# Scores on 77 context keys, both heads of a pair in one matmul with the keys laid apart

## The chip, the cores and the metric

The kernel runs on one core of a Trainium2 chip. The metric is the device time of one launch in microseconds. The engines named here are TensorE (matmuls, PE in the rows, its weight loads PEld), VectorE (DVE), ScalarE (ACT), GpSimd (POOL) and SyncE (SP, which issues transfers).

## The reference, cut to what matters

A decoder of four layers with three blocks each (attention, cross attention, feed forward) works on four batches of 512 tokens with 128 features. After each block stands `x = layernorm(x + block(x))`. Two of the twelve blocks attend with heads of width 64 and have the 77 context tokens among their keys.

```python
# block L0_xattn, 8 heads of 64: keys are the 77 context tokens (with rotary positions) and the 512 tokens themselves
q = (layer_norm(x) @ Wq) * 64 ** -0.5
k = concat([rope(layer_norm(ctx) @ Wk), layer_norm(x) @ Wk]);  v likewise, without rope
# block L3_xattn, 16 heads of 64: keys are the 77 context tokens alone
q = x @ Wq;  k = ctx @ Wk;  v = ctx @ Wv
sim = einsum('bihd,bjhd->bhij', q, k) * 64 ** -0.5
out = softmax(sim) @ v;  out = concat of heads @ Wo (+ bo)
```

## The kernel before

The four batches run as two streams, two batches one after the other in each ("turns"); stream 1 starts 60 planned microseconds behind stream 0. Every stage is a `Program` of Python generators, one per engine, which yield a planned time before each step. `weave` merges the two streams' steps into each engine's queue in order of planned time, so the instructions of one engine run strictly in that order, and a waiting instruction holds the other stream's instructions behind it. Each stream has four PSUM banks of 512 float32 columns and its own set of semaphores.

`attend64` (L904) is the attention with heads of width 64. Both `l0_xattn` (L1075, 8 heads, H//2 = 4 pairs) and `l3_xattn` (L1208, 16 heads, 8 pairs) first project queries and keys, transposed, so that the features lie on the partitions: `qT[:, i, :]` holds the 64 features of head 2i on partitions 0 to 63 and those of head 2i+1 on 64 to 127; `kT` likewise. Queries carry the factor -1/8, so smallest scores are wanted where softmax wants the largest. Then `attend64` has two passes.

The first pass finds each row's smallest score and the sum of the exponentials. Its units stand in `ring`: for each pair the "main" units (512 own keys, `l0_xattn` only: one unit per head and block of 128 rows, eight per pair), then two "tail" units (77 context keys, one per head, with all four row blocks side by side in one bank). Two units are scored in one step of TensorE (L957 to L970); four banks are used in turn, so a step waits until ScalarE has read the units two steps earlier (`scores_read`). VectorE takes the minimum of a unit (L1047 main, L1049 tail), ScalarE takes the exponential with that minimum as bias and sums it (L1011 main, L1014 tail: four activations a unit, one per row block). In `l3_xattn` there are no main units, so the first thing TensorE scores is a tail unit; in `l0_xattn` eight main units come before the first tail.

The tail scores of one head are four matmuls of 64 rows: the stationary operand is a block of 128 queries, the moving one the head's 77 keys.

```python
for jj in range(TJ):
    mm = pe.matmul(tail_scores(u)[:, jj, :], qT[half(h), h // 2, jj * P:(jj + 1) * P], kT[half(h), h // 2, tail_at:NK],
                   start=True, stop=True, tile_position=(64 * (h % 2), 0))
```

VectorE's program of `attend64` begins with waits for the projections, then clears `nm` (L1040, a memset), then follows the plan. Between the passes the logarithm of the sums is taken (L1022), split in three bfloat16 parts and turned by TensorE (L974). The second pass (L984, L986, L995) computes the scores again with the keys on the partitions, exponentiates them (L1032) and multiplies them with the values; `project_out` (L735) applies the last weights.

The steps beside it that are named below: in the projections of `l3_xattn` the keys (L1248), the queries (L1245) and the values (L1250); of the narrow attention with heads of width 8 (`attention8`) L554 (scores, 64 rows, bfloat16), L564 (values), L630 (exponentials on ScalarE) and L669 (causal selection on GpSimd); of `l3_ffn` L2341 (up projection on TensorE), L2369 (tanh on ScalarE) and L2388, L2390 (gating on VectorE). In `l0_xattn` GpSimd has only the two small steps of the norm (L1167, L1169), in `l3_xattn` nothing.

Of the kernel before, what the change touches and what calls it, by code (L numbers as in the profile page):

```python
# [12 lines left out]
ALU = mybir.AluOpType  # L13
# [3 lines left out]
P = 128  # L17
# [239 lines left out]
def half(h):  # L257

    return slice(64 * (h % 2), 64 * (h % 2) + 64)
# [643 lines left out]

def attend64(s, H, qT, kT, tail_at, NK, values, chunks, wo, at, ready, bo=None):  # L904

# [4 lines left out]
    for i in range(PAIRS):  # L910
        if has_main:
            ring += [("main", 2 * i + o, j) for j in range(TJ) for o in range(2)]
        ring += [("tail", 2 * i + o, 0) for o in range(2)]
    D1, D2 = 0.8, 2.1
# [9 lines left out]
    for m in range(PAIRS * NC):  # L924
# [6 lines left out]
    (scores_ready, lows_ready, scores_read, chain, gap_ready, factor_ready, total_ready, log_ready, rows_split, rows_turned, rows_copied, st_ready,  # L931
     exp_done, value_done, pair_copied, branch_ready) = s.signals(
        scores_ready=len(ring), lows_ready=len(ring), scores_read=len(ring), chain=7 + (2 if has_main else 0), gap_ready=1 if has_main else 0,
        factor_ready=1 if has_main else 0, total_ready=1 if has_main else 0, log_ready=1, rows_split=1, rows_turned=1, rows_copied=1,
        st_ready=PAIRS * NC * 2, exp_done=PAIRS * NC * 2, value_done=PAIRS * NC, pair_copied=PAIRS, branch_ready=1)
    low = s.tile("low", [P, S, TJ, H])
# [12 lines left out]
    def tail_scores(n):  # L949

        return bank[n % 4][:, 0:TJ * LC].rearrange("p (j n) -> p j n", j=TJ)

    def tensor(pe):
        for t, kind, u in plan:
            yield t
            if kind == "score":
# [6 lines left out]
                if form == "main":  # L963
                    mm = pe.matmul(bank[u % 4][:], qT[half(h), h // 2, j * P:(j + 1) * P], kT[half(h), h // 2, 0:tail_at],  # L964
                                   start=True, stop=True, tile_position=(64 * (h % 2), 0))
                else:
                    for jj in range(TJ):
                        mm = pe.matmul(tail_scores(u)[:, jj, :], qT[half(h), h // 2, jj * P:(jj + 1) * P], kT[half(h), h // 2, tail_at:NK],  # L968
                                       start=True, stop=True, tile_position=(64 * (h % 2), 0))
                mm.then_inc(scores_ready.sem, 1)  # L970
# [30 lines left out]
    def scalar(a):  # L1001
        for t, kind, u in plan:
            yield t
            if kind == "den":
# [5 lines left out]
                if form == "main":  # L1010
                    ins = a.activation(junk, bank[u % 4][:], ACT.Exp, bias=low[:, 1, j, h:h + 1], scale=-1.0, accum_out=den[:, 1, j, h:h + 1])  # L1011
                else:
                    for jj in range(TJ):
                        ins = a.activation(junk[:, jj * LC:(jj + 1) * LC], tail_scores(u)[:, jj, :], ACT.Exp, bias=low[:, 0, jj, h:h + 1],  # L1014
                                           scale=-1.0, accum_out=den[:, 0, jj, h:h + 1])
                ins.then_inc(scores_read.sem, 1)
# [17 lines left out]
    def vector(v):  # L1034
# [3 lines left out]
        for r in ready:  # L1038
            v.wait_ge(*r)
        link(v.memset(nm[:], 0.0))  # L1040
        for t, kind, u in plan:
            yield t
            if kind == "max":
                form, h, j = ring[u]
                v.wait_ge(*scores_ready(u + 1))
                if form == "main":
                    v.tensor_reduce(low[:, 1, j, h:h + 1], bank[u % 4][:], AX_X, ALU.min).then_inc(lows_ready.sem, 1)  # L1047
                else:
                    v.tensor_reduce(low[:, 0, :, h], tail_scores(u), AX_X, ALU.min).then_inc(lows_ready.sem, 1)  # L1049
            elif kind == "gap":  # L1050
# [24 lines left out]
def l0_xattn(s):  # L1075
# [6 lines left out]
    kT = s.tile("kT0x", [P, H // 2, NK])  # L1082
    values = s.tile("values0x", [P, 5, H, 64])
    kept = s.at
    normal = s.tile("normal0", [P, 5, D])
# [6 lines left out]
    rstd = s.tile("rstd0", [P, 5])  # L1092
    (stats_ready, var_ready, eps_added, rstd_ready, normed, turned, scaled, projected, copied_a, copied_v, rope_parts) = s.signals(
        stats_ready=6, var_ready=5, eps_added=1, rstd_ready=1, normed=5, turned=2, scaled=2, projected=15, copied_a=8, copied_v=7,
        rope_parts=2)
    bank = s.bank
# [67 lines left out]
    def gpsimd(g):  # L1164
# [3 lines left out]
        g.wait_ge(*eps_added(1))  # L1168
        g.tensor_tensor(rstd[:], ve[:], s.minus_half[:, 0:5], ALU.pow).then_inc(rstd_ready.sem, 1)  # L1169

    def vector(v):
# [14 lines left out]
        for u in range(1, len(units), 2):  # L1186
# [8 lines left out]
            else:  # L1195
# [4 lines left out]
    attend, branch_ready = attend64(s, H, qT, kT, T, NK, values, [(c * P, P) for c in range(TJ)] + [(T, LC)], s.w["wo0x"], 0.0,  # L1200
                                    [copied_a(8), copied_v(7)])
    return [project, attend], branch_psum(s), branch_ready


def l3_xattn(s):
# [7 lines left out]
    values = s.tile("values3x", [P, 1, H, 64])  # L1213
    projected, copied_a, copied_v = s.signals(projected=12, copied_a=6, copied_v=6)
    bank = s.bank
# [48 lines left out]

    project = Program(end, tensor=tensor, scalar=scalar, vector=vector)
    attend, branch_ready = attend64(s, H, qT, kT, 0, LC, values, [(0, LC)], w["wo3x"], 0.0, [copied_a(6), copied_v(6)], bo=s.w["bo3x"][:])
    return [project, attend], branch_psum(s), branch_ready

# [1397 lines left out]
```

## Time and profile before

| what | value |
|---|---|
| median of 3 runs | 3139.53 us (3139.38 to 3143.26) |
| the profiled execution | 3141.08 us, span of the profile 3139.4 us |
| TensorE busy | 2623.3 us (84%), 13585 matmul records |
| VectorE busy | 1755.7 us (56%) |
| ScalarE busy | 1299.8 us (41%) |
| GpSimd busy | 630.0 us (20%) |
| mean granted TensorE clock | 0.838 of full speed |

The rows below come from several views of one profiled execution, all in microseconds from the start of the span. The chain of waits follows the work that ended last back from the last instruction; each piece is a start, a length, and the engine and line that held the path. The view of one line lists its instructions with shortest, median and longest duration in nanoseconds and the start of the first and of the last. The windows table gives each engine's busy time in a stretch and the granted clock of TensorE, where 1.00 is 2.4 GHz and 0.50 is 1.2 GHz. The timeline lists instructions in order with the idle time ahead of them in brackets and what ended it. A float32 matmul appears as two records. A TensorE record's form reads "64*128 64x77": stationary operand of 64 rows and 128 columns, moving operand of 64 rows and 77 columns.

### The profile page before, as it was taken

The numbers are of one execution on the slowest core, as the hardware profiler recorded it, in microseconds if no ns is written. First come the engines' busy times: TensorE is split into PE (matmuls) and PEld (weight loads), VectorE is DVE, ScalarE is ACT, GpSimd is POOL, SyncE is SP. The second block draws the span as 40 slices with busy tenths as digits, with TensorE's granted clock in tenths as the row PEclk, the third lists the DMA queues.
The fourth block names the chain that finished last, engine by engine and source line by source line (L and its number), as shares of the span: only waits on it lengthen the run. The fifth ranks groups of instructions, "written<-read, shape, count | busy, mean of one in ns | idle before, by whom it ended". The sixth has DMA issues, their size and how long they took to land.

```text
span 3139.4 us, 39284 instructions
## 1 busy us (share of the span) xinstructions
PE 2623.3 (84%) x13585; PEld 1339.8 (43%) x13585; DVE 1755.7 (56%) x4863; ACT 1299.8 (41%) x3060; POOL 630.0 (20%) x885
## 2 busy tenths in 40 slices
PE   5788898789987887888768988987999788878885
PEld 2233335334543685235323333452345346742353
DVE  5534437645654688625456434486356548776154
ACT  1455621352323542574324555214522344335741
POOL 1320001320112583000123100013201127720000
PEclk7898997788887998878759898977898789988776
DMA  5100002200100002100210000022001000111000
GB/s 178 29 1 1 1 1 53 54 2 21 33 15 1 1 28 49 34 1 31 65 33 4 1 1 1 1 53 53 2 21 34 14 1 1 40 49 22 1 1 7
DMA packets 42057, 73.39 MB, mean 23 GB/s; under 512 B 2881, under 2 KB 34689, under 8 KB 40066
## 3 DMA queue, kind: packets, MB, share of 16 engines
q1 hardware_dynamic: 41282, 69.58, 8.7%
q8 instruction: 108, 1.77, 0.2%
q10 hardware_dynamic: 576, 1.29, 0.1%
q14 instruction: 91, 0.75, 0.1%
HBM read 43.86 MB, written 1.05 MB: 14 GB/s over the span
## 4 chain that ended last, share of the span: by engine, by line
PE 62%; DVE 18%; ACT 9%; issue 7%; DMA 2%; POOL 2%; ACTq 0%; DVEq 0%; POOLq 0%; SPq 0%
PE psum L564 5%; PE psum L984 4%; PE psum L2144 4%; PE psum L995 3%; PE psum L554 3%; DVE floor_s L2243 3%; PE psum L968 2%; PE psum L1519 2%; PE psum L810 2%; PE psum L1811 2%; PE psum L1349 2%; PE psum L735 2%; DVE mx_s L699 2%; ACT PT_s L630 2%; PE psum L1797 2%
## 5 line engine op out<-in xcount | busy, mean ns | idle before, releaser
L630 ACT ACTIVATE PT_s<-psum 128x512 f32<-128x512 f32 (+3 forms) x768 | 341.7, 498 | 266.4 <-PE psum L554 265.0
L386 POOL TENSOR_SCALAR ve<-mv 128x4 f32<-128x4 f32 x48 | 13.6, 283 | 1632.7 <-DVE mv L376 1632.5
L2170 POOL TENSOR_TENSOR buffer<-sim_s 128x1024 f32<-128x1024 f32 x128 | 271.5, 2136 | 162.1 <-DVE floor_s L2243 84.0
L537 PE MATMUL psum<-stacks_s 64*128 64x512 bf16 (+3 forms) x768 | 208.5, 394 | 100.9 <-DMA stacks_s<-parts_s 39.9
L696 DVE CUSTOM_DVE_ANT_0 rest_s<-psum,packed_early 128x128 f32<-128x128 f32 (+3 forms) x512 | 224.3, 487 | 67.7 <-PE psum L537 65.1
L564 PE MATMUL psum<-PT_s,vaug 128*9 128x512 f32 (+3 forms) x1536 | 188.7, 568 | 55.1 <-POOL PT_s L669 38.6
L554 PE MATMUL psum<-stacks_s 64*128 64x512 bf16 (+3 forms) x768 | 201.7, 377 | 36.0 <-ACT PT_s L630 21.7
L669 POOL TENSOR_SCALAR_AFFINE_SELECT PT_s<-PT_s 128x128 f32<-128x128 f32 x512 | 148.5, 301 | 359.6 <-ACT PT_s L630 354.9
L2203 ACT ACTIVATE above_s<-buffer,below_s 128x1024 f32<-128x1024 f32 x128 | 145.6, 1151 | 131.0 <-PE psum L2144 87.1
L1032 ACT ACTIVATE PT_s<-psum 128x512 f32<-128x512 f32 (+1 forms) x224 | 121.2, 593 | 163.9 <-PE psum L986 163.9
L699 DVE TENSOR_REDUCE mx_s<-psum 128x1 f32<-128x512 f32 x256 | 160.1, 686 | 42.8 <-PE psum L537 41.9
L2144 PE MATMUL psum<-packed_early,above_s 128*128 128x128 f32 x1024 | 143.6, 286 | 44.3 <-DVE floor_s L2243 28.6
L2243 DVE TENSOR_SCALAR floor_s<-buffer,thr_s 128x1024 f32<-128x1024 f32 x128 | 155.2, 1246 | 10.0 <-POOL buffer L2170 8.7
L554 PEld LDWEIGHTS psum<-stacks_s 64*128 64x128 bf16 x768 | 51.7, 98 | 248.0 <-ACT PT_s L630 149.4
L537 PEld LDWEIGHTS psum<-stacks_s 64*128 64x128 bf16 x768 | 53.4, 98 | 243.0 <-DVE mx_s L696 87.1
L2144 PEld LDWEIGHTS psum<-packed_early,above_s 128*128 128x128 f32 x1024 | 120.4, 148 | 68.7 <-issue 44.4
L2144 PE MATMUL psum<-packed_early,floor_s 128*128 128x128 f32 x1024 | 140.9, 283 | 0.0
L400 ACT COPY xT<-psum 128x512 f32<-128x512 f32 x44 | 25.8, 587 | 276.4 <-PE psum L394 276.4
L1014 ACT ACTIVATE PT_s<-psum,low_s 128x77 f32<-128x77 f32 x384 | 119.9, 352 | 10.8 <-DVE low_s L1049 10.3
L2144 PEld LDWEIGHTS psum<-packed_early,floor_s 128*128 128x128 f32 x1024 | 123.9, 148 | 0.0
L1047 DVE TENSOR_REDUCE low_s<-psum 128x1 f32<-128x512 f32 x128 | 82.6, 685 | 52.2 <-PE psum L964 51.8
L1011 ACT ACTIVATE PT_s<-psum,low_s 128x512 f32<-128x512 f32 x128 | 87.8, 692 | 47.3 <-DVE low_s L1047 47.0
(444 smaller groups left out, 5124.1 us busy)
## 6 DMA issues: line engine op xcount, KB each, us to landing
stacks_s<-parts_s SPq DMA_DIRECT2D x96, 256.0 KB, 5.5
buffer<-packed_experts SPq DMA_DIRECT2D x36, 384.0 KB, 3.3
buffer<-packed_moe SPq DMA_DIRECT2D x4, 2048.0 KB, 8.3
buffer<-packed_cross SPq DMA_DIRECT2D x4, 2048.0 KB, 7.8
buffer<-packed_product SPq DMA_DIRECT2D x4, 1024.0 KB, 4.8
packed_early<-packed_early SPq DMA_DIRECT2D x1, 2654.0 KB
raw_s<-packed_setup SPq DMA_DIRECT2D x1, 1840.0 KB, 7.6
packed_late<-packed_late ACTq DMA_DIRECT2D x4, 314.0 KB, 3.7
```

The source lines that it names most:

```text
L537: pe.matmul(bank[n % 4][:, 0:n_keys], QS[half(h), h // 2, j * P:(j + 1) * P], KS[half(h), h // 2, 0:n_keys], start=True, stop=True, tile_p ...
L554: pe.matmul(bank[u % 3][:, q0_of(c):T], KS[half(h), h // 2, c * P:(c + 1) * P], QS[half(h), h // 2, q0_of(c):T], start=True, stop=True, ti ...
L564: mm = pe.matmul(OUT[32 * i:32 * i + 9, q0_of(c):T], vaug[:, c, 4 * g + i, :], PT[:, u % 2, i, q0_of(c):T], start=(c == 0), stop=(c == KC ...
L630: a.activation(PT[:, u // 4 % 2, i, q0_of(c):T], bank[u % 3][:, q0_of(c):T], ACT.Exp, scale=scale).then_inc(exp_done.sem, 1)
L669: g_.affine_select(out=blk, in_=blk, compare_op=ALU.is_ge, fill=0.0, base=0, pattern=[[1, P]], channel_multiplier=-1).then_inc(exp_masked. ...
L696: v.tensor_tensor_reduce(junk[:, u % 2, 0:w], bank[n % 4][:, 0:w], s.w["causal"][:, T - w:T], 1.0, -3e38, ALU.add, ALU.max, mx[:, j, h:h + ...
L699: v.tensor_reduce(mx[:, j, h:h + 1], bank[n % 4][:], AX_X, ALU.max).then_inc(scores_read.sem, 1)
L984: pe.matmul(bank[o][0:rows, :], kT[half(o), i, k0:k0 + rows], qT[half(o), i, :], start=True, stop=False, tile_position=(64 * o, 0))
L2144: mm = pe.matmul(CT[:, c * P:(c + 1) * P], rows[:, n % KEPT, c * P:(c + 1) * P], s.w["ident"][:], is_transpose=True, start=(h == 0 and i = ...
L2170: g.tensor_tensor(fs[:, n % 2], m[:, 0, :].unsqueeze(2).to_broadcast([P, NK, NK]), m[:, 1, :].unsqueeze(1).to_broadcast([P, NK, NK]), ALU. ...
L2203: a.activation(above[:, n % KEPT, :], total, ACT.Relu, bias=below[:, j % 2, h:h + 1]).then_inc(risen.sem, 1)
L2243: v.tensor_scalar(floor[:, n % KEPT, :], total, thr[:, j % 2, h:h + 1], thr[:, j % 2, h:h + 1], ALU.is_ge, ALU.mult).then_inc(marked.sem, 1)
```

## The change

The tail scores are taken for both heads of a pair in one matmul over all 128 rows. For that the keys of the two heads lie apart in a new tile, `keys_alone` (128 partitions x pairs x 2 x 77): on partitions 0 to 63 the first 77 columns hold the even head's keys and the second 77 zeros, on 64 to 127 the first 77 hold zeros and the second the odd head's keys. A tail unit is now two row blocks of both heads instead of four row blocks of one head: two matmuls with 128 rows and 154 columns, where there were four with 64 rows and 77 columns. ScalarE's four activations and VectorE's one reduction per unit stay, on other slices. New are a memset of the whole tile on GpSimd (in `l0_xattn` behind the norm's steps, in `l3_xattn` as its only step, when `xT` is ready), two copies on VectorE of each half's keys into the tile, behind the waits for the projections and ahead of the memset of `nm`, and a wait of TensorE for both copies (`keys_apart`) before the first tail scores.

```diff
-        ring += [("tail", 2 * i + o, 0) for o in range(2)]
+        ring += [("tail", 2 * i, 2 * jh) for jh in range(2)]
 ...
-        return bank[n % 4][:, 0:TJ * LC].rearrange("p (j n) -> p j n", j=TJ)
+        return bank[n % 4][:, 0:4 * LC].rearrange("p (j o n) -> p j o n", j=2, o=2)
 ...
-                    for jj in range(TJ):
-                        mm = pe.matmul(tail_scores(u)[:, jj, :], qT[half(h), h // 2, jj * P:(jj + 1) * P], kT[half(h), h // 2, tail_at:NK],
-                                       start=True, stop=True, tile_position=(64 * (h % 2), 0))
+                    if h == 0 and j == 0:
+                        pe.wait_ge(*keys_apart(2))
+                    for jj in range(2):
+                        mm = pe.matmul(tail_scores(u)[:, jj].rearrange("p o n -> p (o n)"), qT[:, h // 2, (j + jj) * P:(j + jj + 1) * P],
+                                       keys_alone[:, h // 2].rearrange("p o n -> p (o n)"), start=True, stop=True)
 ...
-                    for jj in range(TJ):
-                        ins = a.activation(junk[:, jj * LC:(jj + 1) * LC], tail_scores(u)[:, jj, :], ACT.Exp, bias=low[:, 0, jj, h:h + 1],
-                                           scale=-1.0, accum_out=den[:, 0, jj, h:h + 1])
+                    for jj in range(2):
+                        for o in range(2):
+                            n, row, col = 2 * jj + o, j + jj, h + o
+                            ins = a.activation(junk[:, n * LC:(n + 1) * LC], tail_scores(u)[:, jj, o], ACT.Exp, bias=low[:, 0, row, col:col + 1],
+                                               scale=-1.0, accum_out=den[:, 0, row, col:col + 1])
 ...
+        v.wait_ge(*cleared)
+        for o in range(2):
+            v.tensor_copy(keys_alone[half(o), :, o, :], kT[half(o), :, tail_at:NK]).then_inc(keys_apart.sem, 1)
         link(v.memset(nm[:], 0.0))
 ...
-                    v.tensor_reduce(low[:, 0, :, h], tail_scores(u), AX_X, ALU.min).then_inc(lows_ready.sem, 1)
+                    v.tensor_reduce(low[:, 0, j:j + 2, h:h + 2], tail_scores(u), AX_X, ALU.min).then_inc(lows_ready.sem, 1)
 ...
+    keys_alone = s.tile("keys0x", [P, H // 2, 2, LC])
 ...
         g.tensor_tensor(rstd[:], ve[:], s.minus_half[:, 0:5], ALU.pow).then_inc(rstd_ready.sem, 1)
+        g.memset(keys_alone[:], 0.0).then_inc(cleared.sem, 1)
 ...
+    keys_alone = s.tile("keys3x", [P, H // 2, 2, LC])
 ...
+    def gpsimd(g):
+        yield 0
+        g.wait_ge(*xT_ready)
+        g.memset(keys_alone[:], 0.0).then_inc(cleared.sem, 1)
```

## Rows read from the trace of the kernel before

**Rows 1.** Page, part 4: the chain that ended last, by engine

```profile
PE 62%; DVE 18%; ACT 9%; issue 7%; DMA 2%; POOL 2%; ACTq 0%; DVEq 0%; POOLq 0%; SPq 0%
```

**Rows 2.** View of line L968, the tail scores, whole span

```profile
L968 PE MATMUL psum<-kT3x_s,qT3x_s x512: 227/414/494, 1347.5 to 3041.6; 64*128 64x77 f32 x171
...
L968 PE MATMUL psum<-kT0x_s,qT0x_s x256: 272/272/352, 230.7 to 1923.3; 64*128 64x77 f32 x128
```

**Rows 3.** Chain of waits, 215 to 385, `l0_xattn`: start, length, what

```profile
230.80 1.55 PE psum L968 x16
...
272.94 1.13 PE psum L968 x11
...
337.59 1.28 PE psum L968 x13
338.98 0.22 PE psum L968 x2
```

**Rows 4.** Views of lines L735, L2341, L968 in one burst each, full clock

```profile
L735 PE MATMUL psum<-packed_early,qT0x_s x32: 275/275/377, 367.4 to 370.9; 128*128 128x128 f32 x32
...
L2341 PE MATMUL psum<-wgu4T,xqT_s x4: 459/459/534, 1468.2 to 1469.2; 128*128 128x352 f32 x4
...
L968 PE MATMUL psum<-kT0x_s,qT0x_s x16: 272/272/331, 230.7 to 232.1; 64*128 64x77 f32 x16
```

**Rows 5.** Views of lines L2356 and L2341 in one burst each, half clock

```profile
L2356 PE MATMUL psum<-wd4T,hqT_s x12: 421/421/580, 1493.5 to 1496.0; 128*128 128x128 f32 x8, 96*128 96x128 f32 x4
...
L2341 PE MATMUL psum<-wgu4T,xqT_s x4: 791/791/923, 3099.0 to 3100.8; 128*128 128x352 f32 x4
```

**Rows 6.** Chain of waits, 1335 to 1400, stream 0's `l3_xattn`

```profile
1347.64 1.36 PE psum L968 x16
...
1363.78 2.56 PE psum L968 x16
```

**Rows 7.** Windows table: stretch, length, busy PE, PEld, DVE, ACT, POOL, clock, DMA

```profile
1347.00:1356.70 9.70, 7.97 (x78) 5.00 (x74) 3.10 (x7) 8.33 (x34) 0.00 (x0) 1.00 0.00 1
1356.70:1382.00 25.30, 23.61 (x121) 15.25 (x121) 4.78 (x11) 18.77 (x93) 0.00 (x0) 0.50 0.00 1
1382.00:1397.70 15.70, 10.33 (x38) 2.86 (x37) 2.71 (x12) 12.99 (x40) 0.00 (x0) 0.50 0.01 2
1448.90:1455.70 6.80, 6.45 (x25) 5.10 (x25) 2.68 (x11) 1.59 (x3) 0.48 (x1) 0.50 0.56 184
1476.00:1497.00 21.00, 20.24 (x114) 19.03 (x114) 16.05 (x31) 18.55 (x115) 0.00 (x0) 0.50 0.01 2
...
2899.60:2931.00 31.40, 28.40 (x145) 17.83 (x145) 5.60 (x13) 22.09 (x109) 0.00 (x0) 0.50 0.00 1
```

**Rows 8.** Timeline: starts of the three kinds of stage, and projections at 1450

```profile
221.31 0.69 DVE L1047 TENSOR_REDUCE low_s<-psum 128x1 f32<-128x512 f32 x1 [0.63 <-PE psum L964]
...
1346.78 0.48 DVE L1040 MEMSET nm_s<- 128x512 f32 x1 [0.24 <-DVE values3x_s L1232]
...
1450.85 3.54 PE L1248 MATMUL psum<-ctxT,buffer 128*128 128x77 f32 x16
...
1469.56 1.62 PE L968 MATMUL psum<-kT3x_s,qT3x_s 64*128 64x77 f32 x16
...
1471.30 0.48 DVE L1040 MEMSET nm_s<- 128x512 f32 x1
...
1471.39 1.42 PE L2341 MATMUL psum<-wgu4T,xqT_s 128*128 128x352 f32 x4 [0.20 <-DVE h_s L2390]
```

**Rows 9.** Chain of waits, 1460 to 1500, stream 1's `l3_xattn`

```profile
1473.31 2.47 ACT PT_s L1014 x16
...
1496.53 1.28 ACT L1022
```

**Rows 10.** Groups of instructions by form, whole span: busy, mean ns, idle before

```profile
L1595 DVE COPY vaug0f_s<-mix_s 128x256 f32<-128x256 f32 x4 | 1.1, 286 | 0.0
...
L657 POOL MEMSET nm_s<- 128x256 f32 x12 | 3.7, 312 | 0.0
```

More of the change, by code:

```diff
@@ L901, with attend64 @@
 SCALE64 = 64 ** -0.5
-def attend64(s, H, qT, kT, tail_at, NK, values, chunks, wo, at, ready, bo=None):
+def attend64(s, H, qT, kT, tail_at, NK, values, chunks, wo, at, ready, keys_alone, cleared, bo=None):
     PAIRS, NC = H // 2, len(chunks)
@@ L931, in attend64 @@
     (scores_ready, lows_ready, scores_read, chain, gap_ready, factor_ready, total_ready, log_ready, rows_split, rows_turned, rows_copied, st_ready,
-     exp_done, value_done, pair_copied, branch_ready) = s.signals(
+     exp_done, value_done, pair_copied, branch_ready, keys_apart) = s.signals(
         scores_ready=len(ring), lows_ready=len(ring), scores_read=len(ring), chain=7 + (2 if has_main else 0), gap_ready=1 if has_main else 0,
         factor_ready=1 if has_main else 0, total_ready=1 if has_main else 0, log_ready=1, rows_split=1, rows_turned=1, rows_copied=1,
-        st_ready=PAIRS * NC * 2, exp_done=PAIRS * NC * 2, value_done=PAIRS * NC, pair_copied=PAIRS, branch_ready=1)
+        st_ready=PAIRS * NC * 2, exp_done=PAIRS * NC * 2, value_done=PAIRS * NC, pair_copied=PAIRS, branch_ready=1, keys_apart=2)
     low = s.tile("low", [P, S, TJ, H])
@@ L1092, in l0_xattn @@
     rstd = s.tile("rstd0", [P, 5])
-    (stats_ready, var_ready, eps_added, rstd_ready, normed, turned, scaled, projected, copied_a, copied_v, rope_parts) = s.signals(
+    (stats_ready, var_ready, eps_added, rstd_ready, normed, turned, scaled, projected, copied_a, copied_v, rope_parts, cleared) = s.signals(
         stats_ready=6, var_ready=5, eps_added=1, rstd_ready=1, normed=5, turned=2, scaled=2, projected=15, copied_a=8, copied_v=7,
-        rope_parts=2)
+        rope_parts=2, cleared=1)
     bank = s.bank
@@ L1200, in l0_xattn @@
     attend, branch_ready = attend64(s, H, qT, kT, T, NK, values, [(c * P, P) for c in range(TJ)] + [(T, LC)], s.w["wo0x"], 0.0,
-                                    [copied_a(8), copied_v(7)])
+                                    [copied_a(8), copied_v(7)], keys_alone, cleared(1))
     return [project, attend], branch_psum(s), branch_ready
@@ L1213, in l3_xattn @@
     values = s.tile("values3x", [P, 1, H, 64])
-    projected, copied_a, copied_v = s.signals(projected=12, copied_a=6, copied_v=6)
+    keys_alone = s.tile("keys3x", [P, H // 2, 2, LC])
+    projected, copied_a, copied_v, cleared = s.signals(projected=12, copied_a=6, copied_v=6, cleared=1)
     bank = s.bank
@@ L1263, in vector @@
             copy_out(v.tensor_copy, lambda to, of: v.tensor_scalar(to, of, -SCALE64, None, ALU.mult), u, copied_v.sem)
-    project = Program(end, tensor=tensor, scalar=scalar, vector=vector)
-    attend, branch_ready = attend64(s, H, qT, kT, 0, LC, values, [(0, LC)], w["wo3x"], 0.0, [copied_a(6), copied_v(6)], bo=s.w["bo3x"][:])
+    def gpsimd(g):
+        yield 0
+        g.wait_ge(*xT_ready)
+        g.memset(keys_alone[:], 0.0).then_inc(cleared.sem, 1)
+    project = Program(end, tensor=tensor, scalar=scalar, vector=vector, gpsimd=gpsimd)
+    attend, branch_ready = attend64(s, H, qT, kT, 0, LC, values, [(0, LC)], w["wo3x"], 0.0, [copied_a(6), copied_v(6)], keys_alone, cleared(1), bo=s.w["bo3x"][:])
     return [project, attend], branch_psum(s), branch_ready
```

## The prediction

> **What bounds the kernel now.** I read the page's chain of waits first: TensorE holds 62% of the path to the end, VectorE 18%, ScalarE 9% [rows 1]. So what counts of this change is first what it does to TensorE's queue. The line it rewrites is L968, in two places [rows 2]: 256 records of the `kT0x` form (`l0_xattn`) and 512 of the `kT3x` form (`l3_xattn`). A float32 matmul leaves two records, so a pair of heads (2 heads x 4 row blocks) is 16 records before and 4 matmuls, 8 records, after; there are 16 pairs in `l0_xattn` and 32 in `l3_xattn` over the four batches. Then I read the chain in those stages and the windows table for the clock. Three different situations come out.
>
> In `l0_xattn` TensorE is the path without a break at the full clock of 2.4 GHz, and a pair sits on it with 1.55 us [rows 3]. In the `l3_xattn` of stream 0 (beside the other stream's `l3_attn`) the clock is at half from 1356.7 us to 1397.7; TensorE is busy 23.61 of 25.30 us and ScalarE idles 6.5 of them, in the second turn 9.3 of 31.4 [rows 7]. In the `l3_xattn` of stream 1 (beside the other stream's `l3_ffn`) TensorE and ScalarE are both nearly full: 20.24 and 18.55 of 21.00 us, again at half clock [rows 7].
>
> **The price of a record.** At full clock 32 records of 128 columns start from 367.4 to 370.9, so 3.5/31 = 0.113 us apart, and one lasts 275 ns; one of 352 columns lasts 459 [rows 4]. That is (459-275)/224 = 0.82 ns per column, so a record of 154 columns takes an estimated 0.113 + 26 x 0.00082 = 0.134 us, eight of them 1.07. The old pair starts its 16 records from 230.7 to 232.1, 0.09 apart, though each has only 77 columns: narrow records cost almost as much as 128-column ones. At half clock 12 records of 128 columns start in 2.5 us, 0.227 apart, and one lasts 421 against 791 for 352 columns [rows 5]: 0.227 + 26 x 0.00165 = 0.27, eight are 2.16 us.
>
> The neighbours matter too: a pair that follows a 64-row matmul holds the path 1.36 us [rows 6] against 1.55 behind a 128-row one [rows 3], so 0.19 us goes for changing between half and full rows. The new pair has that cost where its neighbours are 64-row (L554, L984) and not where they have 128. One rule speaks against the change: the Trainium skill, "TensorEngine Tiling (Array Packing)", section Key Properties, has row tiles work independently and in parallel, so that the old pair would cost about half of 16 x 0.113, 0.9 us, and the change would add 0.17 to each of 48 pairs, some 8 us. The trace disagrees for this order of issue (four matmuls of one half, then four of the other): 1.55 us.
>
> **l0_xattn, 16 pairs.** Eight have 128-row neighbours: 1.55 - 1.07 = 0.48 each, 3.8 us. Four lie before L984: (1.28 + 0.22) - 1.07 - 0.19 = 0.24 each, 1.0 us. Four end a stage; there the path runs from the first unit's matmuls to VectorE, 1.13 us [rows 3], after the change 3 x 0.134 and one duration of 0.30 and 0.1 for the start: 0.33 less each, 1.3 us. Together 6.1 us. The bounds: 0 if VectorE or ScalarE take over at once, 6.8 if the change of rows costs nothing.
>
> **l3_xattn of stream 0, twice.** At an unchanged clock a pair costs 2.56 us between L554s [rows 6] and 2.16 + 0.2 after, 0.2 less; with 5 slow pairs in the first turn and 6 in the second 2.2 us in all. At full clock TensorE would need half the time and ScalarE would be next: its idle 6.5 and 9.3 us go, and of TensorE's 10.33 busy us of the next stretch [rows 7], also at half clock, about 2.5 on the path each time: 9.0 + 11.8 = 20.8 us.
>
> Which clock? The windows say what lifts it here. From 1448.9 to 1455.7 TensorE was busy 6.45 of 6.80 us at half clock [rows 7], 3.54 of it with 128-row matmuls of 77 columns (L1248) [rows 8], and the clock rose at the end. From 1476 to 1497 it was busy 20.24 of 21.00, nearly as densely, with 64-row matmuls of 77 columns (L968), and it never rose [rows 7]. What I take from the two: before the one rise stood 128-row work, and the 64-row work beside it saw none. After the change L968 has 128 rows, so I expect the clock to come back within these stages; but at full clock a pair is 1.07 us against 2.47 us of its exponentials on ScalarE [rows 9], so TensorE idles in between, and it did so before the fall at 1356.7 (busy 7.97 of 9.70 us). So I count half of the time at each level: (2.2 + 20.8)/2 = 11.5 us. Both ends stay for the range. The Trainium skill, "TensorE: Matmul & The Clock Gate", Part 1, says that the gate follows how busy the engine has been; by that rule alone 20.24 of 21.00 would have lifted the clock, which the row contradicts, and taking records away would lower it (the slower rival below).
>
> **l3_xattn of stream 1, twice: the new wait.** TensorE now waits before its first pair for two VectorE copies of 616 elements on 64 partitions. No row is that copy. A memset of 512 takes 0.48 [rows 8], a copy of 256 takes 0.286 [rows 10]: scaled by length 0.58 to 0.69; 0.6 is nearest to the longer row, so 1.2 for both (0.5 to 1.6 as the bounds). What counts is where they stand: ahead of the memset at 1471.30, which is queued on VectorE behind the other stream's L2388 and L2390 and runs when these are done. TensorE's first pair, now at 1469.56, cannot start before 1472.5, and behind it in TensorE's queue waits that other stream's L2341, now at 1471.39 and itself released by L2390 [rows 8]: 1472.5 + 1.07 = 1473.6, 2.2 us later. On L2341 hang the tanh and then all of L1014 on ScalarE. But from there ScalarE sets the pace: 16 records of L1014 (eight activations, one pair) are 2.47 us, 19.8 of the 23.2 us to the logarithm at 1496.53 [rows 9], and a pair on TensorE falls to 1.07 (2.16 at half clock). ScalarE idled 2.45 of 21.00 there [rows 7]; that idle is what TensorE's slow pairs made, and it pays the 2.2 back. If the clock falls in the new gap, pair and L2341 cost 2.3 more. So -0.2 to +2.1 each, taken as +0.5: 1 us lost in all.
>
> In stream 0's `l3_xattn` the same copies start where the memset does, 1346.78 [rows 8], and end 1347.98, 0.3 after the pair's place on the path now, 1347.64 [rows 6]; the pair is 0.1 shorter (1.36 against 1.07 + 0.19). 0.2 each, 0.5 us lost in all.
>
> **Edits that cost nothing.** The copies in `l0_xattn` (308 elements, 0.35 each) stand before the first reduce, which waits 0.63 us for TensorE anyway [rows 8]; without that cover 0.7 per batch. The first tail pair comes only after eight main scores, so its wait is long over. GpSimd's memsets: 256 elements take 312 ns [rows 10], so 0.75 us (616) and 1.5 us (1232), issued at the start of the projections, some 10 us ahead of the copies. In `l3_xattn` GpSimd is empty [rows 7] and only the next norm is queued behind; in `l0_xattn` the other stream's causal selects (L669) may be, by 0.75 us at most. ScalarE's and VectorE's own score instructions stay in number and length.
>
> **How the numbers follow.** The profiled execution took 3141.08 us, 1.7 around its span of 3139.4; the median of the runs is 3139.53, 1.5 less, and I take the sum off the median. -6.1 - 11.5 + 1.0 + 0.5 = -16.1: 3123.4, rounded **3123 us**. A measurement of this kernel tells 0.2%, 6.3 us, from no change.
> - Forecast, clock up for part of the stages: chance 0.42.
> - Rival 1, the clock holds through stream 0's two stages: -6.1 - 20.8 - 0.4 + 0.5 = -27, 3113 us. For it the two windows above, against it TensorE's idle gaps. 0.22.
> - Rival 2, the clock stays as it is and the wait costs its upper end: -6.1 - 2.2 + 4.2 + 0.5 = -4, 3136 us, no change that counts. 0.20.
> - Rival 3, slower: the clock falls earlier, because TensorE stands 3 us behind the copies (stream 1) and idles more in the first pairs (stream 0), and ScalarE's reserve is not used. Stream 1: 2.2 + 2.3 = 4.5 twice; stream 0: the 7.97 busy us before 1356.7 [rows 7] run at half clock, 4 us on the path, twice. 9 + 8 - 6.1 = +11, 3150 us. It decides once the clock is down before the second pair of both stages. 0.09.
> - The rest, 0.07: the saving in `l0_xattn` is absorbed by VectorE; about 3130.
>
> Faster by over 0.2%: the forecast, rival 1 and half of the last with a little of rival 2, 0.71; within: 0.19; slower: 0.10. The 8-in-10 range takes in most of rivals 1 and 2: 3109 to 3137; the forecast's own is 3115 to 3130.
>
> **What would show it.** L968 with 384 records of 128 rows and 154 columns, 0.13 us apart at full clock; in `l0_xattn` about 1.1 us on the path instead of 1.55; full clock over part of the stretch that lies at 1356 to 1397 now, ScalarE idle there cut by half; in stream 1's stage TensorE idle some 3 us behind the copies and a stage end that moves less than 1 us. It is wrong if records take much over 0.134 us, if the clock stays at half, or if the chain leaves TensorE in `l0_xattn`.

## The result, and the profile after

| | before | after |
|---|---|---|
| median, us | 3140.40 (3133.66 to 3147.92) | 3132.19 (3129.85 to 3134.60) |
| ratio, 95% interval | | 0.9972 (0.9962 to 0.9982): 8.8 us less, 5.7 to 11.9 |
| the profiled execution, us | 3141.08 | 3134.60 |
| mean granted TensorE clock | 0.838 | 0.849 |

The kernel is faster, by a little over half of the 16.1 us forecast. The page of the changed kernel, its busy times and the chain by engine [rows 1]:

```profile
PE 2589.2 (83%) x13201; PEld 1302.8 (42%) x13201; DVE 1766.1 (56%) x4879; ACT 1299.1 (41%) x3060; POOL 635.5 (20%) x893
...
PE 61%; DVE 18%; ACT 10%; issue 7%; DMA 2%; POOL 2%; ACTq 0%; DVEq 0%; POOLq 0%; SPq 0%
```

TensorE lost 384 records and 34 us of busy time, and only a quarter of that came off the span. The view of the new score line (L970) answers to [rows 2] and [rows 4]; the last row is one burst of it, with the start of its first and last record:

```profile
L970 PE MATMUL psum<-keys3x_s,qT3x_s x256: 292/294/627, 1347.7 to 3033.6; 128*128 128x154 f32 x128
...
L970 PE MATMUL psum<-keys0x_s,qT0x_s x128: 294/294/624, 227.8 to 1923.3; 128*128 128x154 f32 x128
...
L970 PE MATMUL psum<-keys0x_s,qT0x_s x8: 294/294/398, 227.8 to 228.8; 128*128 128x154 f32 x8
```

The chain of waits of the changed kernel in `l0_xattn`, start, length, what [rows 3]:

```profile
227.84 1.25 PE psum L970 x8
...
268.50 0.81 PE psum L970 x4
...
331.93 1.30 PE psum L970 x8
```

A pair holds the path for 1.25 us instead of 1.55, the last pair of a stage 0.81 instead of 1.13, and a pair ahead of the second pass (L986, L984 before) 1.30 instead of 1.28 + 0.22.

The windows table of the changed kernel [rows 7]; columns are start and end, length, busy PE, PEld, DVE, ACT, POOL, clock, DMA. The second row runs from the first pair to the logarithm in stream 0's `l3_xattn`, the third the same in stream 1's, first turn:

```profile
1356.70:1382.00 25.30, 16.66 (x92) 7.50 (x92) 5.25 (x12) 24.28 (x122) 0.00 (x0) 0.91 0.00 0
...
1347.70:1383.90 36.20, 24.82 (x141) 11.57 (x141) 8.58 (x19) 34.11 (x155) 0.00 (x0) 0.91 0.00 1
...
1468.70:1495.00 26.30, 16.45 (x86) 13.71 (x86) 19.70 (x38) 22.16 (x134) 0.00 (x0) 0.84 0.00 1
```

The same two stretches of the kernel before:

```profile
1347.50:1389.70 42.20, 35.60 (x206) 20.47 (x204) 8.10 (x18) 34.61 (x156) 0.00 (x0) 0.61 0.00 1
...
1469.60:1497.80 28.20, 24.98 (x151) 22.80 (x150) 21.03 (x40) 22.96 (x134) 0.00 (x0) 0.62 0.00 1
```

In stream 0's stage the clock is at 0.91 instead of 0.61, and ScalarE, with the same 34 us of work, is the engine that is full: 42.2 us became 36.2. In stream 1's stage TensorE has 16.45 us of work in 26.30 where it had 24.98 in 28.20. Both stages got shorter once they had begun. What came before their first pair is in the timeline of the changed kernel in stream 1's stage [rows 8]:

```profile
1443.37 0.23 POOL L386 TENSOR_SCALAR ve<-mv 128x4 f32<-128x4 f32 x1 [0.54 <-DVE mv L376]
...
1444.75 2.00 DVE L380 TENSOR_SCALAR x<-res,mv,rstd 128x128 f32<-128x128 f32 x4 [0.47 <-POOL rstd L388]
...
1445.49 1.18 POOL L1278 MEMSET keys3x_s<- 128x1232 f32 x1 [0.78 <-ACT xT L400]
...
1467.16 0.52 DVE L2405 SCALAR_TENSOR_TENSOR h_s<-h_s,psum 128x352 f32<-128x352 f32 x1
...
1467.60 0.97 DVE L1046 COPY keys3x_s<-kT3x_s 64x616 f32<-64x616 f32 x2
...
1468.72 1.71 PE L970 MATMUL psum<-keys3x_s,qT3x_s 128*128 128x154 f32 x8 [2.65 <-DVE keys3x_s L1046]
...
1470.22 2.55 PE L2356 MATMUL psum<-wgu4T,xqT_s 128*128 128x352 f32 x4
...
1472.81 0.47 ACT L2384 ACTIVATE th_s<-psum 128x352 f32<-128x352 f32 x1 [6.24 <-PE psum L2356]
...
1506.60 0.23 POOL L386 TENSOR_SCALAR ve<-mv 128x4 f32<-128x4 f32 x1 [59.92 <-DVE mv L376]
```

and in that of the kernel before, of which the first and last instant, the norm's step L380, the gating ahead of the first scores (L2390, L2405 after) and the tanh are wanted here:

```profile
1448.03 0.23 POOL L386 TENSOR_SCALAR ve<-mv 128x4 f32<-128x4 f32 x1 [0.54 <-DVE mv L376]
...
1449.41 1.11 DVE L380 TENSOR_SCALAR x<-res,mv,rstd 128x128 f32<-128x128 f32 x4 [0.47 <-POOL rstd L388]
...
1470.72 0.52 DVE L2390 SCALAR_TENSOR_TENSOR h_s<-h_s,psum 128x352 f32<-128x352 f32 x1
...
1472.85 0.46 ACT L2369 ACTIVATE th_s<-psum 128x352 f32<-128x352 f32 x1 [2.71 <-PE psum L2341]
...
1508.12 0.23 POOL L386 TENSOR_SCALAR ve<-mv 128x4 f32<-128x4 f32 x1 [58.74 <-DVE mv L376]
```

TensorE stands 2.65 us for the copies, the other stream's up projection behind it runs at half clock (2.55 against 1.42 [rows 8]), and ScalarE idles 6.24 us until its tanh, where it idled 2.71. In the second turn TensorE stands as long, but the up projection runs at full clock:

```profile
3013.87 1.28 PE L970 MATMUL psum<-keys3x_s,qT3x_s 128*128 128x154 f32 x8 [2.65 <-DVE keys3x_s L1046]
3014.99 1.35 PE L2356 MATMUL psum<-wgu4T,xqT_s 128*128 128x352 f32 x4
```

From norm to norm (starts of L386) this stretch is 1506.60 - 1443.37 = 63.23 us; before it was 60.09. Four such stretches, read from the starts of L386 in every profile, serve as the measure below: the two between norms that hold stream 0's `l3_xattn` (A1, A2 by turn) and the two that hold stream 1's (B1, B2).

| kernel | A1 | B1 | A2 | B2 | sum against before |
|---|---|---|---|---|---|
| before | 126.96 | 60.09 | 131.57 | 61.18 | |
| after | 125.32 | 63.23 | 123.31 | 62.89 | -5.1 |
| after_again | 122.28 | 63.20 | 123.31 | 62.83 | -8.2 |
| e1_l0_only (l3 as before) | 129.21 | 60.88 | 130.69 | 60.04 | +1.0 |
| e2_l3_only | 124.73 | 62.38 | 124.24 | 62.78 | -5.7 |
| e3_gpsimd_copies | 124.47 | 59.43 | 124.06 | 59.70 | -12.1 |
| e3_again | 123.09 | 59.93 | 124.00 | 59.68 | -13.1 |
| e7_l3_gpsimd | 124.49 | 59.36 | 124.13 | 59.72 | -12.1 |
| e4_narrow_full_rows | 132.48 | 64.01 | 128.93 | 65.31 | +10.9 |
| e5_wait_only | 131.52 | 65.98 | 130.00 | 67.08 | +14.8 |
| e8_copies_no_wait | 126.96 | 63.72 | 131.60 | 61.56 | +4.0 |
| e9_wait_l3 | 127.91 | 65.95 | 131.02 | 66.02 | +11.1 |
| e6_alternate_halves | 123.45 | 59.61 | 121.58 | 61.79 | -13.4 |
| e6_again | 123.43 | 59.60 | 125.11 | 61.72 | -9.9 |

The row of e1, whose `l3_xattn` is that of before, and the three kernels with two profiles each say how far one profile can be trusted: up to 3.5 us in a stretch A, up to 1.2 in a stretch B. Stretches that no kernel touches differ by some 3 us between profiles in the same way.

### The profile page after: what moved, and what is told of

The parts are those of the page before. It is cut to its first block, busy times and chain, and to the rows that moved or that the text cites. A ratio compares the mean times of both kernels' runs of the same rounds, so it can differ in the third digit from the quotient of the medians.

```text
span 3132.9 us, 38544 instructions
## 1 busy us (share of the span) xinstructions
PE 2589.2 (83%) x13201; PEld 1302.8 (42%) x13201; DVE 1766.1 (56%) x4879; ACT 1299.1 (41%) x3060; POOL 635.5 (20%) x893
## 3 DMA queue, kind: packets, MB, share of 16 engines
HBM read 43.86 MB, written 1.05 MB: 14 GB/s over the span
## 4 chain that ended last, share of the span: by engine, by line
PE 61%; DVE 18%; ACT 10%; issue 7%; DMA 2%; POOL 2%; ACTq 0%; DVEq 0%; POOLq 0%; SPq 0%
PE psum L564 4%; PE psum L986 4%; PE psum L2159 4%; PE psum L997 3%; DVE floor_s L2258 3%; PE psum L554 3%; ACT PT_s L1018 2%; PE psum L1534 2%; PE psum L810 2%; PE psum L1364 2%; PE psum L735 2%; ACT PT_s L630 2%; PE psum L1826 2%; DVE mx_s L699 2%; PE psum L537 2%
## 5 line engine op out<-in xcount | busy, mean ns | idle before, releaser
L386 POOL TENSOR_SCALAR ve<-mv 128x4 f32<-128x4 f32 x48 | 13.5, 282 | 1609.1 <-DVE mv L376 1608.9
```

## The experiments

### The two places apart

`l0_xattn` changed alone, and `l3_xattn` alone; where `keys_alone` is `None`, `attend64` takes its old branch:

```diff
-    keys_alone = s.tile("keys3x", [P, H // 2, 2, LC])
+    keys_alone = None
 ...
```

(and the same for `keys0x` in the other kernel; memset, copies and wait of that place go with the tile).

> The change in l0_xattn alone; l3_xattn is as before. Theory (the saving there is on TensorE's path): about 6 us off the time before, ratio near 0.998, and a pair holds the path of these stages with about 1.15 us instead of 1.55. Rival (VectorE or ScalarE take over at once, the saving is absorbed): within 1 us of before, with the same distance between the norms that close the stage.

> The change in l3_xattn alone; l0_xattn is as before. Theory (the clock comes back beside l3_attn, and the wait for the copies costs several us beside l3_ffn): 2 to 9 us off, granted clock over 0.8 from 1357 to 1382, TensorE idle some 2.7 us before its first pair beside l3_ffn. Rival (the whole gain of the change comes from l0_xattn's fewer records): within 1 us of before.

`l0_xattn` alone: ratio 0.9985 (0.9977 to 0.9994), 4.7 us less, with the first pair at 1.24 us on the path. `l3_xattn` alone: 1.0005 (0.9996 to 1.0014), no change where 2 to 9 us less were expected, although the granted clock from 1357 to 1382 is 0.90 and the stretches A of its profile are 9.6 us shorter. (The profiled execution took 3130.84 us, 6.3 under the median of this kernel.) So the question became what takes that back.

### The copies moved off VectorE

The changed kernel, with the two copies of `l3_xattn` on GpSimd as soon as the keys are projected; TensorE waits for these instead.

```diff
+        g.wait_ge(*cleared(1))
+        g.wait_ge(*copied_a(1))
+        g.wait_ge(*copied_v(1))
+        for o in range(2):
+            g.tensor_copy(keys_alone[half(o), :, o, :], kT[half(o)]).then_inc(cleared.sem, 1)
 ...
-        for o in range(2):
-            v.tensor_copy(keys_alone[half(o), :, o, :], kT[half(o), :, tail_at:NK]).then_inc(keys_apart.sem, 1)
```

> The changed kernel, but in l3_xattn GpSimd copies the keys apart during the projections, so that TensorE does not wait behind the other stream's gating on VectorE. Theory (the wait costs 2 to 3 us in each of the two stages beside l3_ffn): 3 to 6 us faster than the changed kernel, 11 to 14 us off the time before; no idle of 2.7 us before the first pair. Rival (ScalarE's reserve pays the wait back, as the prediction's lower end had it): as the changed kernel, within 1 us.

Measured: 0.9946 (0.9932 to 0.9960), 17 us less than before. Its timeline in stream 1's stage, as above:

```profile
1446.77 0.23 POOL L386 TENSOR_SCALAR ve<-mv 128x4 f32<-128x4 f32 x1 [0.54 <-DVE mv L376]
...
1454.76 1.46 POOL L1285 COPY keys3x_s<-kT3x_s 64x616 f32<-64x616 f32 x2 [4.68 <-DVE kT3x_s L1241]
...
1469.99 1.21 PE L970 MATMUL psum<-keys3x_s,qT3x_s 128*128 128x154 f32 x8
...
1471.91 1.42 PE L2363 MATMUL psum<-wgu4T,xqT_s 128*128 128x352 f32 x4 [0.71 <-DVE h_s L2412]
...
1506.20 0.23 POOL L386 TENSOR_SCALAR ve<-mv 128x4 f32<-128x4 f32 x1 [49.99 <-DVE mv L376]
```

The keys lie apart 14 us before the first pair, which runs while TensorE would stand for the gating anyway; the up projection follows at full clock, 25.14 us after the norm's step instead of 26.85. The stretches B are 3.8 and 3.2 us shorter than in the changed kernel; the ratios, from two chips, differ by 0.0026, about 8 us. What the copies on VectorE and the wait for them cost in `l3_xattn` is what the forecast had nearly for nothing.

Against the kernel before, the same instants show where the time goes. They are read from the timelines of both turns, in microseconds after the norm's step (the start of L386 that opens a stretch B); the gating is the last one ahead of the first scores of `l3_xattn`.

| kernel, turn | gating ends | up projection starts, takes | tanh starts | next norm |
|---|---|---|---|---|
| before, 1 | 23.2 | 23.4, 1.42 | 24.8 | 60.1 |
| before, 2 | 24.1 | 24.2, 1.42 | 25.7 | 61.2 |
| after, 1 | 24.3 | 26.9, 2.55 | 29.4 | 63.2 |
| after, 2 | 25.1 | 27.3, 1.35 | 28.7 | 62.9 |
| e3_gpsimd_copies, 1 | 25.0 | 25.1, 1.42 | 26.6 | 59.4 |
| e3_gpsimd_copies, 2 | 25.1 | 25.2, 1.42 | 26.7 | 59.7 |

From gating to up projection the wait takes 2.5 and 2.2 us where there were 0.1. But in both changed kernels the gating itself ends about 1 us later or more: it does so 23.2 to 24.2 us after the norm's step in every profile that lacks the memset of `l3_xattn`, and 24.1 to 25.1 in every one that has it.

With `l3_xattn` alone changed and its copies on GpSimd, against the no change of its sibling with the wait:

> The change in l3_xattn alone, with the copies on GpSimd as in the third experiment, so without the wait. Theory (beside l3_attn the change gains 10 to 13 us through the clock, and only the wait took it back): 8 to 13 us off the time before. Rival (l3_xattn gains nothing, with or without the wait, and the third experiment's gain is l0_xattn's): within 3 us of before.

Measured: 0.9955 (0.9938 to 0.9972), 14 us less, with stretches like those of the kernel above to 0.1 us. So `l3_xattn` is worth 14 us with its copies on GpSimd, and nothing with the copies on VectorE and the wait for them.

### The wait and the copies without the change

The kernel before with its 64-row matmuls, but with tile, memset, copies and TensorE's wait:

```diff
+                        if h == 0:
+                            pe.wait_ge(*keys_apart(2))
                         for jj in range(TJ):
                             mm = pe.matmul(old_tail(u)[:, jj, :], qT[half(h), h // 2, jj * P:(jj + 1) * P], kT[half(h), h // 2, tail_at:NK],
```

> The scores as before (64 rows, 77 columns), but the tile, the memsets, the copies on VectorE and TensorE's wait for them are there: the price of the preparation alone. Theory (the wait costs 3 to 4 us in each of the two stages beside l3_ffn, little elsewhere): 6 to 9 us slower than before, first pair there 3 to 4 us later after the norm. Rival (ScalarE's reserve pays for it): within 2 us of before.

Measured: 1.0052 (1.0034 to 1.0069), 16 us more, about twice what the theory had. Its timeline in stream 1's stage and, behind it, its windows row from first pair to logarithm:

```profile
1480.68 0.97 DVE L1062 COPY keys3x_s<-kT3x_s 64x616 f32<-64x616 f32 x2
...
1481.80 1.72 PE L976 MATMUL psum<-kT3x_s,qT3x_s 64*128 64x77 f32 x16 [2.65 <-DVE keys3x_s L1062]
...
1483.45 2.71 PE L2374 MATMUL psum<-wgu4T,xqT_s 128*128 128x352 f32 x4
...
1486.20 0.46 ACT L2402 ACTIVATE th_s<-psum 128x352 f32<-128x352 f32 x1 [6.54 <-PE psum L2374]
```

```profile
1481.80:1511.50 29.70, 27.86 (x150) 24.90 (x150) 20.08 (x38) 22.62 (x134) 0.00 (x0) 0.52 0.00 1
```

The head is the changed kernel's head (2.65 us for the copies, a slow up projection, ScalarE idle 6.5). What follows is not: with the old matmuls TensorE has 27.86 us of work in 29.70 at half clock and cannot make up for a late start: the tanh starts 5.5 and 6.0 us later than before, and each stretch B loses 5.9 us. In the full change the tanh is 4.6 and 3.0 us late and the stretches lose 3.1 and 1.7; there TensorE has room (16.45 us of work in 26.30). The same with the wait and the copies in `l3_xattn` alone, and with the copies everywhere but no wait:

> The wait experiment in l3_xattn alone (old matmuls; tile, memset, copies and the wait before the first pair there, none of it in l0_xattn). Theory 1, what costs is the first pair of l3_xattn's stage, which nothing precedes, and l0_xattn's wait is long over when it comes: +13 to +16 us, nearly all of the 16. Theory 2, the copies and memset in l0_xattn cost their share too (eight stages' worth of copies against four main units): +5 to +10 here.

> The kernel before with the memsets on GpSimd and the two copies on VectorE added as in the wait experiment, but TensorE does not wait for them (nobody reads the tile). With the wait this cost 16 us. Theory 1, it is TensorE standing behind the copies, with the other stream's up projection queued behind its wait: without the wait +0 to +4 us. Theory 2, it is the copies' place in VectorE's queue (0.97 us ahead of the reductions and the other stream's gating, 48 copies in all some 5 us): +8 to +16 us also without the wait.

In `l3_xattn` alone: 1.0046 (1.0033 to 1.0059), 14 us more, so of the 16 at most a few belong to `l0_xattn`. Without the wait: 1.0032 (1.0020 to 1.0044), 10 us more, in the second theory's range (the profile has 16 copies, not the 48 of that expectation): adding the copies and the memsets costs by itself. The timeline of that kernel shows one reason:

```profile
1448.60 2.00 DVE L380 TENSOR_SCALAR x<-res,mv,rstd 128x128 f32<-128x128 f32 x4 [0.47 <-POOL rstd L388]
...
1449.34 1.18 POOL L1294 MEMSET keys3x_s<- 128x1232 f32 x1 [0.77 <-ACT xT L400]
```

Beside GpSimd's memset VectorE's L380, which ends the norm ahead of the other stream's `l3_ffn`, takes 2.00 us for its four instructions instead of 1.11. This is so in every profile that has the memset and in none that lacks it, in both turns. It is one instruction of the four that stands, as the view of L380 at this place in the changed kernel shows (shortest, median and longest in nanoseconds):

```profile
L380 DVE TENSOR_SCALAR x<-res,mv,rstd x4: 342/344/1224, 1444.8 to 1445.5; 128x128 f32<-128x128 f32 x4
```

The gating, behind it in VectorE's queue, ends 1.9 and 0.5 us later than before in this kernel. Another reason is the copies on the path of VectorE, from the chain of waits of the same kernel:

```profile
1472.24 0.47 DVE keys3x_s L1060
1472.74 0.48 DVE keys3x_s L1060
...
1479.48 10.60 PE psum L974 x62
```

Here the copies precede the memset of `nm` and the first reduction, and later a full TensorE holds the path for 10.60 us. How the cost divides stays open: by the stretches copies and memsets make 4.0 and the wait the other 10.8 of 14.8, by the ratios they make 10 of 16. The profiled execution without the wait is 6.4 us over that of the kernel before, 4.0 of them in these stretches.

### Rows or width

The changed kernel with each matmul of 154 columns split into two of 77, still over 128 rows:

```diff
-                        mm = pe.matmul(tail_scores(u)[:, jj].rearrange("p o n -> p (o n)"), qT[:, h // 2, (j + jj) * P:(j + jj + 1) * P],
-                                       keys_alone[:, h // 2].rearrange("p o n -> p (o n)"), start=True, stop=True)
+                        for o in range(2):
+                            mm = pe.matmul(tail_scores(u)[:, jj, o, :], qT[:, h // 2, (j + jj) * P:(j + jj + 1) * P],
+                                           keys_alone[:, h // 2, o, :], start=True, stop=True)
```

> The changed kernel, but each 154-column matmul is split in two of 77 columns over the same 128 rows: as many records as before, rows as after. Theory (what brings the clock back beside l3_attn is the full rows): granted clock over 0.8 from 1357 to 1382 as in the changed kernel; but 16 records at 0.113 are 1.8 us a pair, 0.25 more than before in l0_xattn, 4 us lost there, so 0 to 4 us off the time before in all. Rival (the fewer and wider records bring the clock back): clock 0.5 there and 5 us or more slower than before.

Measured: 1.0064 (1.0048 to 1.0080), 20 us more, and a clock of 0.66 from 1357 to 1382, between the two expectations. The chain in `l0_xattn`, one burst of the line, and the window from first pair to logarithm in stream 0's stage, three views of this kernel:

```profile
232.92 1.94 PE psum L971 x16
```

```profile
L971 PE MATMUL psum<-keys0x_s,qT0x_s x16: 275/275/334, 232.8 to 234.6; 128*128 128x77 f32 x16
```

```profile
1350.20:1394.00 43.80, 36.54 (x205) 22.03 (x205) 8.59 (x19) 34.30 (x155) 0.00 (x0) 0.76 0.00 1
```

Sixteen records over 128 rows start 1.8/15 = 0.12 us apart and hold the path 1.94 us, 0.39 more than the old sixteen on halves. Full rows lift the clock from 0.61 to 0.76 without any saving in records, and the stage is no shorter for it. Over full rows the gain takes the eight wider records instead of sixteen.

### The order of the halves

The kernel before, no new tile, copy or wait: only the four matmuls of one head and the four of the other are issued in turn instead of one head after the other, each head into its own bank.

```diff
-                    for jj in range(TJ):
-                        mm = pe.matmul(tail_scores(u)[:, jj, :], qT[half(h), h // 2, jj * P:(jj + 1) * P], kT[half(h), h // 2, tail_at:NK],
-                                       start=True, stop=True, tile_position=(64 * (h % 2), 0))
+                    if h % 2:
+                        continue
+                    for jj in range(TJ):
+                        for o in range(2):
+                            mm = pe.matmul(tail_scores(u + o)[:, jj, :], qT[half(o), h // 2, jj * P:(jj + 1) * P], kT[half(o), h // 2, tail_at:NK],
+                                           start=True, stop=True, tile_position=(64 * o, 0))
 ...
```

> The kernel before, but the 64-row tail matmuls of a pair are issued head by head in turn, each head into its own bank, with no new tile, copy or wait. Theory (two 64-row matmuls on different halves run together once they are neighbours in the queue): a pair takes about 8 x 0.113 + 0.2 = 1.1 us at full clock instead of 1.55, no wait beside l3_ffn, so 8 to 17 us off. Rival (halves that alternate do not run together with new weights each time): a pair at 1.5 us or more, as before within 3 us.

Measured: 0.9939 (0.9924 to 0.9954), 19 us less, more than twice what the change brought. The chain in `l0_xattn` and in stream 0's `l3_xattn`, one burst, and the window from first pair to logarithm:

```profile
226.64 1.05 PE psum L971 x16
...
1368.41 1.97 PE psum L971 x16
```

```profile
L971 PE MATMUL psum<-kT0x_s,qT0x_s x16: 272/272/331, 226.6 to 227.4; 64*128 64x77 f32 x16
```

```profile
1341.40:1378.40 37.00, 27.81 (x208) 13.03 (x204) 7.47 (x18) 34.24 (x156) 0.00 (x0) 0.70 0.00 1
```

The same sixteen records now start 0.8/15, some 0.05 us apart instead of 0.09, and a pair holds the path 1.05 us instead of 1.55, 1.97 instead of 2.56 at half clock [rows 3, 6]. In stream 0's stage ScalarE becomes the full engine here too. The two best kernels side by side on one chip:

> The change with l3_xattn's two copies on GpSimd during the projections, a second time, beside the kernel with the halves in turn on the same chip. Theory 1 (what the two gained against the kernel before is real and the same size): 14 to 19 us under before, within 3 us of the other. Theory 2 (the other, which needs no copies and no tile, is better): 3 to 8 us over it.

> The kernel before with only the order of issue changed: the tail matmuls of the two heads, each on its own 64 rows and into its own bank, issued in turn. A second time, beside the one with copies on GpSimd. Theory 1: 16 to 20 us under before and within 3 us of the other. Theory 2: 3 to 8 us under the other.

0.9927 (0.9914 to 0.9940) for the copies on GpSimd and 0.9938 (0.9923 to 0.9953) for the halves in turn, 23 and 19 us less than before: the intervals overlap, neither is shown to be the better one, and the second needs neither tile nor copies. A second series of the changed kernel, on another chip than the first:

> The changed kernel once more, on the same chip as the other three, for comparison: 6 to 12 us off the time before in either theory; 4 to 8 us above the l3_xattn-with-GpSimd kernel plus l0_xattn's 5 us if the wait is what costs, level with that sum if it is not.

0.9971 (0.9961 to 0.9982), 9 us less. On that chip `l3_xattn` alone with its copies on GpSimd has a median 5.6 us lower (3125.33 against 3130.95), though it leaves out what `l0_xattn` saves.

## Why the prediction was half right

Its sum was -6.1 (`l0_xattn`), -11.5 + 0.5 (stream 0) and +1.0 (stream 1). By the runs the three are -4.7 (the kernel with `l0_xattn` alone; -7.2 to -1.9 by its interval), -9.9 (A1 and A2 of the changed kernel; -12.9 in its second profile) and +4.8 (B1 and B2, alike in both profiles): -9.8 or -12.8, against -8.8 measured. The first two terms are not told from the forecast by these runs, the second by two errors that cancel; stream 1's missed by 3.8 us. The 3 us by which the two profiles differ in A1 lie ahead of the first pair; from there to the norm both are 4.9 to 5.0 us shorter than before in the first turn and 8.5 in the second.

- **The price of a record.** Right: 0.134 was estimated; eight start from 227.8 to 228.8, 1.0/7 = 0.14, and the new bursts last as long as the columns say.
- **l0_xattn.** Direction right, size off. Of the terms, 4 x 0.33 at the stage ends came out (1.13 to 0.81) and 4 x 0.24 ahead of the second pass nearly (0.20). The term "1.55 - 1.07 = 0.48 each" failed: the new pair is 1.25, so 0.30. The 1.55 was a piece of the path, with the ends of the burst in it (its starts span 1.4), while 1.07 was eight spacings without them. With 0.30 the sum is 2.4 + 0.8 + 1.3 = 4.5 us, and 4.7 was measured.
- **The clock in stream 0's stage.** The step "I count half of the time at each level" failed upward: the clock was at 0.91 from first pair to logarithm, as in rival 1. That it gave 10 us and not rival 1's 20.8 is the other miss of that step: the stage fell by 6.0 and, in the second turn, 9.8 us (45.5 to 35.7 until the logarithm), about ScalarE's idle 6.5 and 9.3 as said, but of that the norm at the end kept 4.9 and 8.5, and the 2.5 us each that were counted for the stretch behind did not come; its clock is still only 0.61 from 1382.0 to 1397.7. That the two errors nearly cancel is luck.
- **The reading of the two windows.** With narrow matmuls over full rows the clock of the stage was 0.76 where it was 0.61, in the direction that was read. That 64-row work saw no rise is no rule: with the halves in turn the clock is 0.70 in the same stage. The Trainium skill, "TensorE: Matmul & The Clock Gate", Part 1, with its gate by how busy the engine was, would have had the clock lower with less work; 24.82 busy of 36.20 us at 0.91 against 35.60 of 42.20 at 0.61 says otherwise here.
- **The new wait in stream 1's stage.** This term failed most: "so -0.2 to +2.1 each, taken as +0.5" became +3.1 and +1.7. The wait itself had the right place and nearly the right size: it puts 2.4 and 2.0 us between gating and up projection where 2.2 was forecast (a copy took 0.48 us, not 0.6). What failed is the sum around it. The gating ends 1.1 and 1.0 us later, ahead of any wait, beside a memset that was put at nothing (below). The fall of the clock, named and left out of the middle, came in the first turn only and made the up projection 1.1 us longer. So the tanh starts 4.6 and 3.0 us late. And "it pays the 2.2 back" holds for the kernel with copies on GpSimd, which from tanh to norm makes up 2.4 and 2.5 us, as ScalarE's idle 2.45 said; the changed kernel makes up 1.5 and 1.3. Why it is less there, no run shows.
- **The wait in stream 0's stage,** 0.5 in all: A1 and A2 of the changed kernel's two profiles lie between 2.2 us below and 0.9 above those of the kernel with copies on GpSimd, within what a stretch can tell.
- **The edits that cost nothing.** For `l0_xattn` the cover held, as far as 14 us (the wait in `l3_xattn` alone) against 16 can tell. For the memsets on GpSimd it did not: "In `l3_xattn` GpSimd is empty" looked at GpSimd's queue only; L380 on VectorE loses 0.89 us beside each memset of stream 1. With the gating some 1 us later in each turn this is about 2 of the 3.8 us by which stream 1's term missed, though the end of the gating scatters by 0.9 us without any memset.
- **The rule on row tiles.** The text said that the trace disagreed "for this order of issue", and so it is: with the halves in turn, four and four, the pair costs 1.05 us, near the 0.9 that the rule gave and below the new pair's 1.25. What the text left out is that the order could be changed, and that this alone is worth more than the change.

Not settled: the parts do not add up. `l0_xattn` alone and `l3_xattn` alone sum to about -3 us (-4.7 + 1.6), together they are -8.8. In `l3_xattn` alone the stretches say -5.7 and the medians no change; its profile is of an execution faster than most. Stretches that the kernels share, and that differ by some 3 us either way between profiles, are large enough to hold the difference; no run isolated it.

## What to carry to other kernels

Where an operand must be rearranged before the first matmul of a stage, look for the engine that can do it while the operand is still waiting for its siblings; a wait at the head of an in-order queue costs what the other stream has queued behind it, and the reserve that seems to pay for it must be counted once. An instruction added to an idle engine can still cost another engine's time, so look at what runs beside it. Before merging two half-array matmuls into one, try issuing them in turn. When subtracting one cost from another, take both as pieces of the path or both as spacings.

## What the runs showed of the hardware

- Two halves of TensorE's rows overlap when their matmuls are issued in turn: float32 records of 64 rows and 77 columns some 0.05 us apart against 0.09 in runs of four matmuls of one half. The Trainium skill, "TensorEngine Tiling (Array Packing)", Key Properties, has row tiles work independently and in parallel; the trace agrees for this order and not for the other.
- A VectorE instruction can stand for the whole of a GpSimd memset: of four L380, 0.34 us each, the one that met the memset of 1.18 us took 1.22. The Trainium skill, "SBUF — State Buffer", section "SBUF: two separate sides", has GpSimd share a pair of ports with a VectorE instruction in a two-port mode, as an exclusive lock for the whole instruction; 1.22 us beside 1.18 agrees with that, while the mode of L380 is not shown here.
- The clock from first pair to logarithm in stream 0's stage was 0.61 with sixteen half-row records a pair in runs of one half, 0.70 with the halves in turn, 0.76 with sixteen records over full rows and 0.91 with eight. TensorE was busy 35.60 of 42.20, 27.81 of 37.00, 36.54 of 43.80 and 24.82 of 36.20 us in them: neither busy time nor rows alone put the four in order.
